# Finer steps by token tile and FFN half row, and the quantisation of the FFN input on VectorE, in a fused two-layer transformer kernel

**Trace summary.** How to read it: one execution, slowest core, us unless ns; L and a number is a source line. 1 busy time by engine, 2 the same in 40 slices (tenths; PEclk the granted TensorE clock), 3 DMA queues, 4 the chain that set the end, 5 groups by cost and what they waited for, 6 DMA issues and landing times.

```text
span 217.4 us, 4153 instructions; the slowest of 8 cores (212.3 to 217.4 us)
## 1 busy us (share of the span) xinstructions
PE 190.3 (88%) x1526; PEld 148.5 (68%) x1526; DVE 157.9 (73%) x294; ACT 96.4 (44%) x180; POOL 86.7 (40%) x109
## 2 busy tenths in 40 slices
PE   5659789399998999898999799889698899999993
PEld 2228566387565698466666597788586799898682
DVE  6888687737899799987477439986735865478483
ACT  2033957088845646477302241323551255562350
POOL 7155565863893837955332134630700010001000
PEclk9988999879999999999999999999999999999999
DMA  6701737605350003400000460000437200000101
GB/s 174 210 3 47 212 107 120 174 10 141 104 160 18 0 3 106 184 4 0 0 3 2 115 179 1 1 0 4 87 85 203 64 5 1 4 0 5 48 2 48
DMA packets 12388, 14.30 MB, mean 66 GB/s; under 512 B 1616, under 2 KB 11344, under 8 KB 12368
## 3 DMA queue, kind: packets, MB, share of 16 engines
q1 hardware_dynamic: 9056, 8.20, 13.5%
q10 hardware_dynamic: 2256, 3.48, 6.4%
q0 software_dynamic: 1056, 2.36, 3.7%
HBM read 7.15 MB, written 0.52 MB: 35 GB/s over the span
## 4 chain that ended last, share of the span: by engine, by line
PE 47%; DVE 16%; issue 9%; DMA 9%; POOL 7%; ACT 6%; SPq 3%; ACTq 1%; POOLq 0%
PE ps L915 5%; PE ps L865 4%; DMA q_rows<-nm 4%; PE ps L832 4%; PE ps L796 4%; PE ps L764 4%; PE ps L957 4%; DVE negm L1223 3%; ACT work L1046 3%; SPq L579 3%; POOL work L543 3%; PE ps L844 2%; DMA q_rows<-qk 2%; DMA work<-in_x 2%; PE ps L943 2%
## 5 line engine op out<-in xcount | busy, mean ns | idle before, releaser
L1223 DVE TENSOR_REDUCE negm<-ps 128x4 f32<-128x768 f32 (+4 forms) x40 | 38.9, 1001 | 7.8 <-PE ps L799 5.4
L1046 ACT ACTIVATE work<-ps 128x1024 f32<-128x1024 f32 (+3 forms) x40 | 32.4, 832 | 24.4 <-PE ps L836 8.7
L728 PE MATMUL ps<-identb 128*128 128x512 bf16 x112 | 30.8, 407 | 2.2 <-POOLq L608 2.2
L612 POOL TENSOR_TENSOR ln_rs<-ln_ve,neg_half 128x2 f32<-128x2 f32 x8 | 5.8, 723 | 53.5 <-DVE ln_ve L1135 53.5
L543 POOL TENSOR_TENSOR work<-work,q_scale 128x768 f32<-128x768 f32 (+2 forms) x12 | 16.2, 1351 | 26.4 <-DVE work L540 26.4
L832 PE MATMUL ps<-q_rows,k_rows 128*128 128x256 f32 (+1 forms) x96 | 16.8, 310 | 5.3 <-DMA q_rows<-nm 4.4
L980 ACT ACTIVATE work<-ps 128x256 f32<-128x256 f32 (+3 forms) x38 | 16.5, 436 | 10.2 <-PE ps L865 6.4
L796 PE MATMUL ps<-k_rows,q_rows 127*128 127x128 f32 (+3 forms) x64 | 17.9, 382 | 2.4 <-DMA q_rows<-qk 1.3
L728 PEld LDWEIGHTS ps<-identb 128*128 128x128 bf16 x112 | 10.8, 103 | 13.2 <-issue 3.2
L832 PEld LDWEIGHTS ps<-q_rows,k_rows 128*128 128x128 f32 x96 | 14.1, 201 | 7.1 <-issue 4.5
L865 PE MATMUL ps<-work 128*32 128x256 f32 (+3 forms) x352 | 17.7, 322 | 0.0
(11 more groups left out here) (142 smaller groups left out, 498.2 us busy)
## 6 DMA issues: line engine op xcount, KB each, us to landing
q_rows<-qk SPq DMA_DIRECT2D x24, 128.0 KB, 2.5
k_rows<-qk SPq DMA_DIRECT2D x24, 128.0 KB, 2.5
w_first<-in_w_gu POOLq DMA_DIRECT2D x1, 1536.0 KB, 8.2
work<-in_w_att ACTq DMA_DIRECT2D x2, 512.0 KB, 6.1
work<-in_w_qkv ACTq DMA_DIRECT2D x2, 384.0 KB, 5.6
work<-in_w_gu SPq DMA_DIRECT2D x2, 384.0 KB, 8.5
w_gu_h<-in_w_dn POOLq DMA_DIRECT2D x1, 768.0 KB, 5.6
work<-in_w_dn ACTq DMA_DIRECT2D x2, 352.0 KB, 3.4
```

Source lines behind the costliest of these rows:

```text
L728: pe.matmul(ps[:, bank, :], identb[:, :], repeated(identb, 4), start=True, stop=True, skip_group_check=True)
L1046: act.activation(dst, head_columns(s, n, heads)[:, :, skip:n], ACT.Exp, scale=HD ** -0.5)\
L1223: dve.tensor_reduce(dst, src, AX_X, ALU.max, negate=True).then_inc(sems["max_done"], 1)
```

**Old kernel.**

| what | value |
|---|---|
| device time, median of 3 runs | 220.22 us (218.78 to 228.43) |
| the profiled execution: its own time | 219.16 us |
| its span, slowest core (cores 212.3 to 217.4) | 217.4 us |
| PE matmul busy | 190.3 us (88%), 1526 instructions |
| of it the warm matmuls (L728, x112) | 30.8 us |
| DVE busy | 157.9 us (73%) |
| ACT busy | 96.4 us (44%) |
| POOL busy | 86.7 us (40%) |

**Computes.**

```python
def fp4(x):                       # blocks of 16 along the last axis
    xb = x.reshape(*x.shape[:-1], -1, 16)
    scale = max(max(abs(xb)) / 6, 1e-12)      # per block
    return nearest_of(0, .5, 1, 1.5, 2, 3, 4, 6)(abs(xb / scale)) * sign(xb) * scale
x = x + causal_attention(layernorm(x) * gamma + beta)       # 16 heads of 16
h = layernorm(x)
x = x + fp4(silu(fp4(h) @ fp4(w_gate).T) * (fp4(h) @ fp4(w_up).T)) @ fp4(w_down).T   # 704 wide
x = x + window_attention(layernorm(x))       # 16 heads, window of 64, biases, Wo
x = x + silu(h @ wg.T) * (h @ wu.T) @ wd.T   # h = layernorm(x); int8-valued weights, 768 wide
```

**Modification.**

- Layernorm, its transposes (`tp`, `tpF`, `tpO`), the high and low parts of these, and the product with Wo go by token tile (128 tokens) and no longer by side.
- `xq` goes by token tile, and its parts 1 and 3 (divide, multiply) move from GpSimd to VectorE.
- `u`, `hq`, `hT` and `dn` go by token tile and part of the hidden row, now 384 and 320 columns (before: `u` in halves of 352 columns, `hq` and `dn` in whole rows of 704). ScalarE no longer copies the up product; VectorE multiplies it out of PSUM, in place of GpSimd.
- `rows` sends three DMAs of four heads, with queries and keys together, in place of six of eight heads for queries or keys. The first heads of a pair of groups can thus start after three.
- The low part of h1 in the last FFN is taken by GpSimd and no longer by VectorE; the last sum and the store go by token tile.
- The small constants are loaded in two DMAs in place of five, and the first weight piece waits for x.
- The negated maxima are transposed by token tile. The column order of queries and keys on the host is changed to match. Scratch tiles of the quantisation are kept apart by part.
- The order lists of all engines are new. The list of PE has 65 warm matmuls, before 112.

```diff
+HALVES = ((0, 384), (384, 320))
...
 "PE": """
...
+pv.1.3.0@7 pv.1.3.1 pv.1.3.2 pv.1.3.3 warm.1@2 out.1.3@7 warm.3@2 u.1.2@1 u.1.3@6 wt.5.0@2 wt.5.1@4 hT.1.0@0
+warm.10@3 dn.1.0@5 hT.1.1@0 warm.9@3 tpF.2.0@1 dn.1.1 hT.1.2@7 u.2.0@3 warm.3@2 dn.1.2@2 hT.1.3@1 tpF.2.1@0 u.2.1@6
+dn.1.3 u.2.2@4 warm.1@3 tp.2.0@7 hT.2.0@3 tp.2.1@0 u.2.3@1 qk.2.0@0 dn.2.0@6 hT.2.1@7 qk.2.1@5 dn.2.1 warm.2@3
+max.2.0.0@1 max.2.0.1@3 v.2@0 hT.2.2@1 negmax.2.0@6 max.2.1.0@2 max.2.1.1@6 dn.2.2@4 hT.2.3@3 exp.2.0.0@1
...
 "DVE": """
...
+lnF.1.1.0 wq.4.0 max.1.3.0 max.1.3.1 max.1.3.2 lnF.1.1.1 lnF.1.0.0 wq.4.2 lnF.1.0.1 out.1.0 xq.1.0.0 max.1.3.3
+xq.1.0.1 wq.5.0 xq.1.0.2 out.1.1 xq.1.0.3 xq.1.1.0 xq.1.1.1 tpF.1.0 xq.1.1.2 wq.5.2 u.1.0 xq.1.1.3 u.1.1 out.1.2
+hq.1.1.0 hq.1.0.0 hq.1.1.2 out.1.3 tpF.1.1 lnF.2.1.0 lnF.2.0.0 hq.1.0.2 lnF.2.0.1 u.1.2 xq.2.0.0 hq.1.2.0 xq.2.0.1
+u.1.3 lnF.2.1.1 hT.1.0 xq.2.1.0 xq.2.0.2 hq.1.2.2 hT.1.1 xq.2.0.3 hq.1.3.0 tpF.2.0 xq.2.1.1 dn.1.1 xq.2.1.2 hq.1.3.2
...
                 elif kind == "rows":
-                    c = step[2]
+                    g = step[2]
+                    c, s, heads = g // 2, att(i)[1], heads_of(g)
                     if att(i)[0] == 1:
-                        sp.wait_ge(*at("exp_scores", ("exp", 1, 2 * c + 1, len(exp_jobs(1)) - 1)))
-                    s = att(i)[1]
-                    if att(i)[0] == 0:
+                        sp.wait_ge(*at("exp_scores", ("exp", 1, g, len(exp_jobs(1)) - 1)))
+                    else:
                         sp.wait_ge(*at(f"k_padded{i}", ("kpad", i, c)))
                         sp.wait_ge(*at(f"q_padded{i}", ("qpad", i, c)))
-
-                    for part, done in ((0, "qk_hi"), (1, "qk_ready")):
-                        sp.wait_ge(*at(done, ("qk", i, c)))
-                        for n, pick in enumerate(PASSES):
-                            r = slice(n, KX, KX // HD)
-                            for which, dst in enumerate((q_rows[s][c][r, :, :], k_rows[c][r, :, s * HS:(s + 1) * HS])):
-                                if pick[which] == part:
-                                    sp.dma_start(dst.bitcast(F32), qk[c][:, 2 * which + part, :].bitcast(F32))\
-                                      .then_inc(sems[f"rows_in{c}"], 16)
+                    for n, (of_q, of_k) in enumerate(PASSES):
+                        sp.wait_ge(*at("qk_ready" if of_q or of_k else "qk_hi", ("qk", i, c)))
+                        dst = rows[c][n:KX:KX // HD, heads, :, s * HS:(s + 1) * HS].rearrange("d h w n -> d (h w) n")
+                        src = qk[c][g % 2 * GH * HD:(g % 2 + 1) * GH * HD, of_q:3 + of_k:2 + of_k - of_q, :]
+                        sp.dma_start(dst.bitcast(F32), src.bitcast(F32))\
+                          .then_inc(sems[f"rows_in{g}"], 16)
...
-                elif kind == "xq" and step[2] == 1:
-                    pool.wait_ge(*at("qx1", ("xq", i, 0)))
-                    quant_divide(pool, 2, region("xhF")).then_inc(sems["qx2"], 1)
-                elif kind == "xq" and step[2] == 3:
-                    pool.wait_ge(*at("qx3", ("xq", i, 2)))
-                    quant_scaled(pool, 2, region("xhF"), region("xhF")).then_inc(sems["xq_ready"], 1)
...
+                elif kind == "h1":
+                    w = step[2] % 2
+                    pool.wait_ge(*at("h1_hi", step))
+                    pool.tensor_tensor(h1[step[2] % 3][1], g_h[w], h1[step[2] % 3][0].bitcast(F32), ALU.subtract)\
+                        .then_inc(sems["h1_last"], 1)
...
-                elif kind == "u":
-                    t, w = step[2] // 2, step[2] % 2
-                    pool.wait_ge(*at("act_ready", step))
-
-                    pool.wait_ge(*at("hq_ready", ("hq", i - 1, t, 3)))
-                    pool.tensor_tensor(h_raw[t][:, w * HALF:(w + 1) * HALF], f_tanh[w], f_up[w], ALU.mult)\
-                        .then_inc(sems["h_ready"], 1)
...
                 if kind == "tp":
-                    for t in range(T):
-                        pe.wait_ge(*at("xh_ready", ("ln", i, 1), t + 1))
-                        for c in range(EC):
-                            last = pe.transpose(by_chunk(s)[:, c, t * P:(t + 1) * P], xh[:, t, c * P:(c + 1) * P],
-                                                ident[:, :])
+                    t = step[2]
+                    pe.wait_ge(*at("xh_ready", ("ln", i, t, 1)))
+                    for c in range(EC):
+                        last = pe.transpose(by_chunk(s)[:, c, t * P:(t + 1) * P], xh[:, t, c * P:(c + 1) * P], ident[:, :])
...
+                    first, wide = HALVES[h]
+                    pe.wait_ge(*at("xTF_ready", ("tpF", i, t)))
+                    pe.wait_ge(*at("wt_lo", ("wt", 3, 1)))
+                    for bank, col in ((s, first), (s + 1, I0 + first)):
                         n = 0
                         for c in range(EC):
                             for xp, wp in PASSES:
-                                last = pe.matmul(ps[:, bank, 0:HALF], xTF[xp][:, c, t * P:(t + 1) * P],
-                                                 w_gu0[wp][:, c, col:col + HALF], start=(n == 0), stop=(n == 5))
+                                last = pe.matmul(ps[:, bank, 0:wide], xTF[xp][:, c, t * P:(t + 1) * P],
+                                                 w_gu0[wp][:, c, col:col + wide], start=(n == 0), stop=(n == 5))
                                 n += 1
                     last.then_inc(sems["gu_ps"], 1)
-                    bank_reader[banks] = [at("act_ready", step), at("tanh_ready", step)]
...
                 elif kind == "dn":
-                    pe.wait_ge(*at("hT_ready", ("hT", i, step[2], 1)))
-                    pe.wait_ge(*at("wt_lo", ("wt", NW - 1, 1)))
-                    n = 0
-                    for c in range(IC0):
+                    r = step[2] % 2
+                    pe.wait_ge(*at("hT_ready", ("hT", i, step[2])))
+                    pe.wait_ge(*at("wt_lo", ("wt", NW - 1, r)))
+                    n = 9 * r
+                    for c in range(3 * r, 3 * r + 3):
                         for hp, wp in PASSES:
                             last = pe.matmul(ps[:, s, 0:E], hT0[hp][:, c * P:(c + 1) * P], w_dn0[wp][:, c, :],
                                              start=(n == 0), stop=(n == 3 * IC0 - 1))
                             n += 1
                     last.then_inc(sems["dn_ps"], 1)
-                    bank_reader[banks] = [at("x_ffn", step)]
+                    if r:
+                        bank_reader[banks] = [at("x_ffn", step)]
...
-                    act.activation(f_tanh[w], ps[:, s, 0:HALF], ACT.Tanh, scale=0.5)
-                    copy(f_up[w], ps[:, s + 1, 0:HALF]).then_inc(sems["tanh_ready"], 1)
+                    act.activation(f_tanh[w], ps[:, s, 0:HALVES[w][1]], ACT.Tanh, scale=0.5).then_inc(sems["tanh_ready"], 1)
...
                 elif kind == "xq":
-                    if step[2] == 0:
-                        dve.wait_ge(*at("xhF_ready", ("lnF", i, 1)))
-                        quant_scale(ch.link, 2, region("xhF"), TINY_SCALE).then_inc(sems["qx1"], 1)
-                    elif step[2] == 2:
-                        dve.wait_ge(*at("qx2", ("xq", i, 1)))
+                    t = step[2]
+                    if step[3] == 0:
+                        dve.wait_ge(*at("xhF_ready", ("lnF", i, t, 1)))
+                        quant_scale(ch.link, 2 + t, xhF[:, t, :], TINY_SCALE).then_inc(sems["qx1"], 1)
+                    elif step[3] == 1:
+                        dve.wait_ge(*at("qx1", ("xq", i, t, 0)))
+                        quant_divide(dve, 2 + t, xhF[:, t, :]).then_inc(sems["qx2"], 1)
+                    elif step[3] == 3:
+                        dve.wait_ge(*at("qx3", ("xq", i, t, 2)))
+                        quant_scaled(dve, 2 + t, xhF[:, t, :], xhF[:, t, :]).then_inc(sems["xq_ready"], 1)
+                    elif step[3] == 2:
+                        dve.wait_ge(*at("qx2", ("xq", i, t, 1)))
                         if rounded:
                             dve.wait_ge(*rounded)
                         rounded = at("qx3", step)
-                        quant_round(ch.link, region("xhF")).then_inc(sems["qx3"], 1)
+                        quant_round(ch.link, xhF[:, t, :]).then_inc(sems["qx3"], 1)
...
                 elif kind == "u":
-
-                    w = step[2] % 2
+                    n, wide = step[2], HALVES[step[2] % 2][1]
+                    half = f_tanh[n % 2]
                     dve.wait_ge(*at("tanh_ready", step))
-                    stt(f_tanh[w], f_tanh[w], 1.0, ps[:, s, 0:HALF], ALU.add, ALU.mult).then_inc(sems["act_ready"], 1)
+                    ch.link(stt(half, half, 1.0, ps[:, s, 0:wide], ALU.add, ALU.mult))
+
+                    dve.wait_ge(*at("hq_ready", ("hq", i - 1, n, 3)))
+                    tt(h_part(h_raw, n), half, ps[:, s + 1, 0:wide], ALU.mult).then_inc(sems["h_ready"], 1)
...
-                    stt(x_flat[fside], ps[:, s, :], 0.5 * INT_SCALE**3, x_flat[fside], ALU.mult, ALU.add)\
```

(140 more changed lines are left out.)

317 lines of the change are left out of this document (154 added, 163 removed).

**Predicted.** Latency was taken as the bound where the change acts. Gains of 3 + 1 + 3 + 4 + 2 = 13 us, less about 2 us of added costs, took 220.2 to 209 us, 203 to 216 in 8 of 10 cases.

**Effect.** Run time went up by 1.8%.

The changed kernel takes 223.76 us (median of 4 runs), the kernel before 220.09 us in the same measurement. The ratio is 1.018, with a 95% interval of 1.0095 to 1.027: slower by about 1.8%. The ratio and its interval come from the fast runs alone, without those in which the cores of a die ran at a lower clock. The forecast was 209 us.

What follows compares the result with a forecast made beforehand.

Steps and rivals of the forecast that it cites:

- its sentence on the other side: Counter-case: VectorE's added load makes attention's maxima late, fewer warm matmuls lower the clock; about 222 us, slower by over 2% 0.06.
- FFN input: FFN of side 1, scale to multiply (5.7 us before): by tile, the first tile is ready 3 us earlier.
- Hidden row: FFN of side 1, input to last multiply: halves overlap engines, up product leaves GpSimd, early down product; about 4 us less.
- The case that the prediction set against itself: VectorE's queue grows by 10 us, attention's maxima come late, the clock falls; about 222 us, slower by over 2% 0.06.
- Start: Kernel start: three row DMAs in place of six and layernorm by tile let first scores begin some 3 us earlier.
- Attention 3: Rows of attention 3: gains about 1 us in the same way as the start.
- Nothing gained from 167 to 198 us: Stage from 167 to 198 us: TensorE is busy 30.4 of 31 us, so nothing there gets shorter.
- Tail: Last FFN: low part leaves VectorE, and tiles shorten the last layernorm and sum; 2 us.

**Why the prediction was wrong.**

The forecast was 209 us, faster by 11 us; measured were 223.8 us, slower by 1.8% (0.95 to 2.7%).

**Main cause.** The new order lists have two faults, and mending either takes away the whole loss of 1.8%. Beside the runs that follow the kernel before took 218.2 us, and the ratios are to that.

The first is a wait. The DMA of the row maxima of attention 2 stands in SyncE's list behind row DMAs that wait for VectorE, and TensorE stands idle for 8.0 us. With this DMA moved ahead of them, the wait fell to 1.3 us and the kernel took 218.9 us, ratio 1.0006 (0.996 to 1.005). Little of this gain came by the clock: its mean on the slowest core was 0.946 with the wait and 0.948 without.

The second is the clock. TensorE has 65 warm matmuls in place of 112 to fill its waits, and its clock falls to half in and after such waits. In the changed kernel the slowest core was granted 0.57 of the full clock, in the mean, from 142 to 153 us, in and behind the wait of 8.0 us, and 0.66 from 18 to 28 us; the eight cores of the kernel before had 0.95 to 1.00 in the first of these stretches and 0.98 to 1.00 in the second. With 56 more warm matmuls in the waits, and the late maxima left as they are, the kernel took 218.2 us, ratio 1.0005 (0.996 to 1.006), and the cores, which had ended at 217.0 to 222.0 us, ended at 214.6 to 215.9. With 30 of them, in the wait of 8 us alone, the clock there was 1.00 again but the kernel took 222.7 us, ratio 1.017: the slowest core had its low stretches elsewhere.

The DMA moved and 40 more warm matmuls together gave 216.8 us, ratio 0.989 (0.979 to 0.999): 1.8% each, 2.9% together. In the middle of the eight cores the two add up: it ended at 218.6 us in the changed kernel, at 214.7 with the DMA moved, at 215.2 with the warm matmuls and at 210.4 with both. The kernel's time gains less, since it is that of the slowest core, which kept stretches at the lower clock.

**The clock had no term in the sum.** The prediction did name a falling clock with fewer warm matmuls, but only inside its sentence on the other side, behind late maxima; in the sum it took the 47 dropped matmuls as idle work. Of the levels 1.2 and 2.4 GHz it is the lower one that the slowest core had at 144 to 147 us (0.50), in the middle of its idle time. The Trainium skill ("TensorE: Matmul & The Clock Gate", section "HAM oscillation — how this bites in real kernels") describes matmuls that start at the lower clock because a wait for data left TensorE idle; the trace agrees: 8.0 us idle, and 0.57 in the mean from 142 to 153 us.

**The queue order was not read.** The prediction took SyncE's list only for its number of issues. The maxima of attention 2 stood behind all its row DMAs before, too, but then VectorE took the two low parts of queries and keys one after the other, and the last row DMA was issued 6.7 us ahead of the maxima. The new lists put the second low part on VectorE behind steps of the FFN and a layernorm; it came at 143.4 us, 4.2 us after the maxima had been ready to go (139.2). So their DMA landed at 149.4 us, and TensorE's scores began at 149.6; with it moved ahead they began at 141.4. Behind the scores stands the last down product of the FFN, on which attention 3 hangs. The order lists show this, the rows of the kernel before can't. Whether the low part moved forward in VectorE's list would have done the same was not run.

**FFN input: the first tile 3 us earlier.** Wrong by kind and by size. The prediction summed the durations of six vector operations, 0.35 us each, and three small ones, as if they ran back to back: 2.7 us. On 256 columns one took 0.42 us, against 0.69 on 512, so a split costs 22% more, and the nine together took 3.2 us. And in VectorE's list these nine alternate with those of the hidden row, the low parts and layernorm of other steps: the first tile took 8.6 us from its scale to its multiply, both took 15.8 us, where the side had taken 5.7. A tile whose steps queue on a full engine does not end after its own durations: 5.4 of the 8.6 us went to other steps. For the small sizes the Trainium skill ("VectorE: DVE Perf Modes", section "⚠️ The TRN2 errata — SBUF-src ops pay a fixed extra latency per instruction") says that many small tiles pay a fixed cost each; the 0.42 against 0.69 us agree.

**Hidden row: about 4 us less.** It took 24.4 us from the finished input to the last multiply, before 25.2: 0.8 us. From the scale of the input to the last multiply of the hidden row the chain got longer, 40.2 us against 30.9. It began 15 us earlier, since attention 1 ended earlier (its last row sums were taken at 93.8 us, before at 109.2), and so ended 5.7 us earlier (139.9 against 145.6); the wait of 8 us then took that.

**VectorE.** The case that the prediction set against itself (222 us, measured 223.8) named VectorE's load, with 10 us more; it was 13.7 us (171.6 against 157.9), and 34.0 of 36 us were busy from 92 to 128 us, before 23.3. That it makes the chains long is read from the traces. The maxima that it expected late were late in SyncE's queue, and not for their own work on VectorE. With scale, divide and multiply of the FFN input back on GpSimd the kernel took 223.8 us, ratio 1.024, no faster than without; but VectorE was busy only 1.5 us less, since other operations of it got longer, so this run hardly tests the load. The same move to VectorE made alone in the kernel before cost 0.5% (0.2 to 0.8%), with 4.3 us more on VectorE, though the chain of the input took 5.2 us in place of 5.7. The rest of its added load (product with up, split operations) was not undone.

**Start: right.** The first scores of attention 0 began at 21.3 us in place of 25.0, 3.7 us for a forecast of 3. **Attention 3: no gain**; its first maxima were taken at 168.4 us, before at 168.0. **Nothing gained from 167 to 198 us: too kind.** TensorE had been idle for 10 of the 36 us from 133 to 169, so more work was left: the product with Wo of attention 3 ended 35 us after the first maxima, before 30. **Tail: 2 us forecast, 0.6 measured.** From the end of that product to the end of the span it took 18.65 us, before 19.2; in the last link the low part on GpSimd takes 0.73 us of the chain, where VectorE's piece took 0.35.

**What stays open.** With both faults mended the kernel is 1.1% faster than before (the middle of the eight cores ended at 210.4 us, before at 215.3), and not 5%. That the missing part is VectorE's full list is argued from the trace and was not shown by a run: only a small part of its load was taken back, and the finer grain itself was not undone.

**What to carry to other kernels.**

When an order list is replaced, read it queue by queue: for each DMA or step that a scarce engine waits for, look at what stands ahead of it in the same list and what that waits for. Count the warm matmuls that go as a cost until the waits that they filled are gone too; here 56 of them were worth 1.8%, and on eight cores one core with one more low stretch sets the time, so look at each core's clock before a null result is believed. Beside the list, ask when each of its steps gets its input: a list that is harmless as long as one engine is early holds up another when that engine is late. Cutting steps finer shortens a chain only where the engines that carry it have room; on an engine that is busy 34 of 36 us, the time of a chain is set by its place in the list and not by its durations.

**What the runs showed of the hardware.**

The same program on eight cores met the lower clock in different places: in the changed kernel core 1 had 1.00 from 18 to 28 us and ended at 217.1 us, core 6 had 0.66 there and ended at 222.0. The matmuls that fill waits (0.43 us each in the changed kernel's page, modelled ends included) cost less than the clock gave back: with 56 more of them every core ended at 215.9 us or before, where the earliest core of the changed kernel had ended at 217.0. A float32 vector operation took 0.42 us on 256 columns and 0.69 us on 512, so 256 more columns cost 0.27 us, which leaves 0.15 us per operation (0.42 less 0.27). With three operations of each tile of the FFN input moved from VectorE to GpSimd, others on VectorE got longer (on 384 columns 0.56 us became 0.73, in the mean of four), so VectorE lost 1.5 us of busy time and not the 6.4 us that had moved.
